# Logits in three turns over the strips instead of two, retrieval sums spread over more of the run, and another order of small work at the first pass

## The diff under test

The logits are made in three turns over the 25 strips: groups 0 and 1 (eight tiles a strip), then group 2 (four tiles a strip), then group 3 (four tiles a strip). So 75 strips are loaded, and 75 high and low parts made, instead of 50; the tiles are still 400. The sums are 26, 26 and 74 in passes 1, 2 and 3, then two for three tiles (162 sums, up to tile 246). Group 2's dense part moves to tiles 100 to 132, group 3's to tiles 160 to 277. In the last pass VectorE's sums wait for the pooled pair before them. In the counting stage and pass 0 the splits of the table, the reciprocals, the rows of the retrieved ids and the end of lanes 0 and 1 take other places; the lanes 2 and 3 and the stores on GpSimd's queue have other indices in the list of batches.

```diff
-PIECES_PASS = {0: (7, ..., 18), 1: (27, 28, 29, 30, 31, 32, 33, 34, 35, 36, 37, 38)}
-PIECES_LOGITS = {2: (58, 60, 62, 64, 66, 67, 68, 69, 71, 73, 75, 77),
-                 3: (102, 104, 106, 108, 163, 164, 165, 166, 168, 170, 172, 174)}
-MIX_LOGITS, SUM_LOGITS, LOW_LOGITS = {2: 79, 3: 176}, {2: 84, 3: 179}, {2: 86, 3: 181}
-ADDS_PASS = (0, 34, 68, 140)
+PIECES_PASS = {0: (7, ..., 18), 1: (28, 29, 30, 31, 33, 34, 35, 36, 37, 38, 39, 40)}
+PIECES_LOGITS = {2: (100, 102, 104, 106, 112, 113, 114, 115, 117, 119, 121, 123),
+                 3: (160, 162, 164, 166, 256, 257, 258, 259, 261, 263, 265, 267)}
+MIX_LOGITS, SUM_LOGITS, LOW_LOGITS = {2: 125, 3: 270}, {2: 130, 3: 275}, {2: 132, 3: 277}
+ADDS_PASS = (0, 26, 52, 126)
...
         free = deque((group, None) for group in range(LANES * lane, GROUPS))
+        free += [(group, ("lane", 1)) for group in range(lane, LANES * lane)]
         free.append((GROUPS, ("low",)))
-        free += [(group, ("lane", 1)) for group in range(lane, LANES * lane)]
...
-    LAST = 2 * NS * HALF_BLOCKS
+    GROUP_BLOCKS = G // P
+    TURNS = 3 * NS
+    STEPS = [(t, j) for t in range(TURNS) for j in range(2 * GROUP_BLOCKS if t < NS else GROUP_BLOCKS)]
+    LAST = len(STEPS)
...
         def adds_by_block(n):
-            return min(len(pl.adds), ADDS_PASS[NG - 1] + max(0, n - 3))
+            return min(len(pl.adds), ADDS_PASS[NG - 1] + max(0, n - 3) * 2 // 3)
...
-                if index == 4:
+                if index == 3:
                     store_lane(0)
                     store_lane(1)
                 for turn in range(turns):
-                    if index == 6 + 2 * turn:
+                    if index == 3 + 2 * turn:
...
-                    if index == 46 + 2 * turn:
+                    if index == 34 + 3 * turn // 2:
...
             prepare_ids(1)
-            make_ret_rows(LANES, NB)
...
-                    if g == 0 and i == 0:
+                    if g == 0 and i == 8:
                         make_recip(0)
-                    if g == 1 and i < LANES:
-                        finish_lane(i)
+                    if g == 0 and i == 10:
+                        make_ret_rows(LANES, NB)
+                    if g == 0 and i in (36, 38):
+                        finish_lane((i - 36) // 2)
...
+                    if g == NG - 1 and i > 0:
+                        wait_pair(dve, g * NP + i - 1)
...
-                if j == 3 and t + 1 < 2 * NS:
+                if j == (3 if t < NS else 1) and t + 1 < TURNS:
                     low_strip(t + 1)
...
-                if q == 124:
-                    act.wait_ge(scale_made, 1)
-                    split_high(0)
-                    split_high(1)
-                    split_high(2)
+                if q in (119, 121, 123):
+                    if q == 119:
+                        act.wait_ge(scale_made, 1)
+                    split_high((q - 119) // 2)
...
-                if j == 2 and t + 1 < 2 * NS:
+                if j == (2 if t < NS else 0) and t + 1 < TURNS:
                     high_strip(t + 1)
...
             def make_logits(n):
-                t, j = divmod(n, HALF_BLOCKS)
-                half = t // NS
+                t, j = STEPS[n]
+                g = group_of_step(t, j)
...
-                if j % 4 == 0:
-                    pe.wait_ge(fused_low, 2 * half + j // 4 + 1)
+                if j % GROUP_BLOCKS == 0:
+                    pe.wait_ge(fused_low, g + 1)
```

More of the change, by code:

```diff
@@ L37 @@
 EXP_BIAS = 127
-PIECES_PASS = {0: (7, 8, 9, 10, 11, 12, 13, 14, 15, 16, 17, 18), 1: (27, 28, 29, 30, 31, 32, 33, 34, 35, 36, 37, 38)}
-PIECES_LOGITS = {2: (58, 60, 62, 64, 66, 67, 68, 69, 71, 73, 75, 77),
-                 3: (102, 104, 106, 108, 163, 164, 165, 166, 168, 170, 172, 174)}
-MIX_PASS, SUM_PASS, LOW_PASS = {0: 20, 1: 40}, {0: 23, 1: 43}, {0: 24, 1: 44}
-MIX_LOGITS, SUM_LOGITS, LOW_LOGITS = {2: 79, 3: 176}, {2: 84, 3: 179}, {2: 86, 3: 181}
-ADDS_PASS = (0, 34, 68, 140)
+PIECES_PASS = {0: (7, 8, 9, 10, 11, 12, 13, 14, 15, 16, 17, 18), 1: (28, 29, 30, 31, 33, 34, 35, 36, 37, 38, 39, 40)}
+PIECES_LOGITS = {2: (100, 102, 104, 106, 112, 113, 114, 115, 117, 119, 121, 123),
+                 3: (160, 162, 164, 166, 256, 257, 258, 259, 261, 263, 265, 267)}
+MIX_PASS, SUM_PASS, LOW_PASS = {0: 20, 1: 42}, {0: 23, 1: 45}, {0: 24, 1: 46}
+MIX_LOGITS, SUM_LOGITS, LOW_LOGITS = {2: 125, 3: 270}, {2: 130, 3: 275}, {2: 132, 3: 277}
+ADDS_PASS = (0, 26, 52, 126)
 class Plan:
@@ L125, in pooling_program, with ended, group_of_step @@
     NS, W = pl.strips, pl.width
-    HALF_BLOCKS = NB // 2
-    LAST = 2 * NS * HALF_BLOCKS
+    GROUP_BLOCKS = G // P
+    TURNS = 3 * NS
+    STEPS = [(t, j) for t in range(TURNS) for j in range(2 * GROUP_BLOCKS if t < NS else GROUP_BLOCKS)]
+    LAST = len(STEPS)
+    def ended(t):
+        return sum(1 for turn, j in STEPS if turn <= t)
+    def group_of_step(t, j):
+        return j // GROUP_BLOCKS if t < NS else t // NS + 1
     with ExitStack() as scope:
@@ L148, in pooling_program @@
         identity = sb("identity", [P, P], F32)
+        last_row_t = sb("last_row_t", [P, 2], F32)
         b_rec_t = sb("b_rec_t", [P, KH], F32)
@@ L181, in pooling_program @@
         scratch_at = side + 3 * NORM_CHUNKS * H * 4
[L182 to L186, removed]
+        columns_i = part_of(counts, scratch_at, P * 4, I32)
+        last_row_i = last_row_t[:, 0:1].bitcast(I32)
+        last_row = last_row_t[:, 1:2]
+        after_lanes = gathered[:, LANES * LANE:].rearrange("p a h -> p (a h)")
+        wrapped = after_lanes[:, 0:NB * K]
+        chunk_i = after_lanes[:, NB * K:2 * NB * K].bitcast(I32)
         w_rec = part_of(counts, 0, 8192, F32).rearrange("p (k n) -> p k n", k=KH)
@@ L357, in load_bias @@
                 if t >= 2:
-                    sp.wait_ge(logits_moved, HALF_BLOCKS * (t - 1))
+                    sp.wait_ge(logits_moved, ended(t - 2))
                 sp.dma_start(bias[:, t % 2], proj_b.rearrange("(a n) -> a n", a=1)[:, c * W:(c + 1) * W]
@@ L405, in _ @@
             store_pool(NG - 1)
-            for t in range(2 * NS):
-                if t + 2 < 2 * NS:
+            for t in range(TURNS):
+                if t + 2 < TURNS:
                     load_strip(t + 2)
-                if t == 11:
+                if t == 17:
                     load_pool(3)
-                if t + 1 < 2 * NS:
+                if t + 1 < TURNS:
                     load_bias(t + 1)
@@ L504, in _ @@
                         gather_lane(3, turn)
-                if index == 44:
+                if index == 33:
                     store_lane(2)
-                if index == 80:
+                if index == 59:
                     store_lane(3)
-                if index == 82:
+                if index == 61:
                     load_ret(0)
-                if index == 126:
+                if index == 110:
                     load_ret(1)
-                if index == 214:
+                if index == 212:
                     load_ret(2)
@@ L641, in scale_out @@
             def scale_out(t):
-                half, c = divmod(t, NS)
+                c = t % NS
+                first, last = (0, 2) if t < NS else (t // NS + 1, t // NS + 2)
                 dve.drain()
-                dve.tensor_scalar(out_scale[:, t % 2], fused_unscale[:, 2 * half:2 * half + 2],
+                dve.tensor_scalar(out_scale[:, t % 2, 0:last - first], fused_unscale[:, first:last],
                                   strip_unscale[:, c:c + 1], None, ALU.mult)
@@ L733, in _ @@
             dve.drain()
-            for n in range(LAST):
-                t, j = divmod(n, HALF_BLOCKS)
+            for n, (t, j) in enumerate(STEPS):
                 r, v = divmod(n, ROWS)
@@ L743, in _ @@
                 dve.scalar_tensor_tensor(rows[:, r % ROW_SLOTS, v], logit_ps[n % BANKS][:, 0:W],
-                                         out_scale[:, t % 2, j // 4:j // 4 + 1], bias[:, t % 2],
+                                         out_scale[:, t % 2, j // GROUP_BLOCKS:j // GROUP_BLOCKS + 1], bias[:, t % 2],
                                          ALU.mult, ALU.add).then_inc(logits_moved, 1)
@@ L747, in _ @@
                     scale_strip(t + 1)
-                if j == 3 and t + 1 < 2 * NS:
+                if j == (3 if t < NS else 1) and t + 1 < TURNS:
                     low_strip(t + 1)
-                    if t + 1 != NS:
+                    if (t + 1) % NS > 0:
                         scale_out(t + 1)
@@ L755, in _ @@
                 dense_step(n, MIX_LOGITS, SUM_LOGITS, LOW_LOGITS)
-                if n == NS * HALF_BLOCKS - 1:
+                if t + 1 in (NS, 2 * NS) and n + 1 == ended(t):
                     dve.drain()
-                    scale_out(NS)
+                    scale_out(t + 1)
                     dve.drain()
@@ L838, in square_strip @@
                 if c >= 2:
-                    act.wait_ge(logits_made, HALF_BLOCKS * (c - 1))
+                    act.wait_ge(logits_made, ended(c - 2))
```

(17 more changed lines are left out.)

## The computation

```python
mask = (sequence_ids != 0)[..., None]
seq_emb = jnp.where(mask, item_embeddings[jnp.clip(sequence_ids - 1, 0)], 0.0)
pooled = seq_emb.sum(axis=1) / jnp.maximum(mask.sum(axis=1), 1)
user_rep = pooled @ W_rec.T + b_rec
retrieved = item_embeddings[retrieved_indices].mean(axis=1)
gate = jax.nn.sigmoid(jnp.concatenate([user_rep, retrieved], axis=1) @ gate_W.T + gate_b)
fused = gate * user_rep + (1.0 - gate) * retrieved
logits = fused @ proj_W.T + proj_b          # 2048 x 12500
```

## Where the time went without the edit

| what | value |
|---|---|
| time, median of 3 runs | 2319.06 us (2318.86 to 2321.26) |
| the profiled execution's own time | 2322.34 us |
| its span in the trace | 2320.6 us |
| mean granted TensorE clock | 0.968 |
| TensorE matmuls busy | 2137.7 us (92%) |
| VectorE busy | 1491.1 us (64%) |
| GpSimd busy | 1142.5 us (49%) |
| first logit tile begins, last one ends | 1137.7 us, about 2316 us |
| 48 logit matmuls (four tiles) in the chain, after the sums have ended | 10.13 us |
| a gate piece (16 records of TensorE) in the chain | 6.87 us |
| TensorE waits for VectorE's emptying of tiles, whole run | 22.8 + 3.6 us |
| TensorE waits for VectorE's keys, 300 to 560 us and 560 to 860 us | 10.3 us and 23.4 us |
| TensorE waits for the first low part of the table (pass 0 begins) | 7.8 us |
| shares of the DMA engines' span: indirect gathers, loads, stores of logits | 34.5% for 218.16 MB, 28.8% for 232.21 MB, 11.9% for 102.41 MB |
| memory traffic, 1500 to 1550 us and 1850 to 1900 us | 305 and 159 GB/s |

### One profiled run, no edit

How to read it: one execution, slowest core, us unless ns; L and a number is a source line. 1 busy time by engine, 2 the same in 40 slices (tenths; PEclk the granted TensorE clock), 3 DMA queues, 4 the chain that set the end, 5 groups by cost and what they waited for, 6 DMA issues and landing times. The chain is left out here.

```text
span 2320.6 us, 31173 instructions
## 1 busy us (share of the span) xinstructions
PE 2137.7 (92%) x12548; PEld 1089.6 (47%) x12548; DVE 1491.1 (64%) x1701; ACT 716.1 (31%) x947; POOL 1142.5 (49%) x830
## 2 busy tenths in 40 slices
PE   5669999987999989999998978998999999999999
PEld 4545554544545544444443433443444444444444
DVE  8998898866878764462786656876625444444343
ACT  6856775443445442232311111211112110011110
POOL 5673541888648887775488874888400000000000
PEclk9779999999999999999999989999999999999999
DMA  9998995999769999897788885988824544444453
GB/s 305 333 201 277 309 323 200 269 249 239 243 211 241 251 235 386 284 339 241 238 299 294 280 282 181 314 294 284 281 85 155 173 165 159 173 164 158 160 173 111
DMA packets 205197, 554.76 MB, mean 239 GB/s; under 512 B 20992, under 2 KB 104192, under 8 KB 201728
## 3 DMA queue, kind: packets, MB, share of 16 engines
q0 software_dynamic: 77632, 218.16, 34.5%
q1 hardware_dynamic: 74624, 232.21, 28.8%
q10 hardware_dynamic: 52800, 102.41, 11.9%
HBM read 416.21 MB, written 136.48 MB: 238 GB/s over the span
## 5 line engine op out<-in xcount | busy, mean ns | idle before, releaser
L950 PE MATMUL pooled_ps<-mid,ring 128*128 128x512 f16 x3136 | 740.6, 385 | 18.9 <-DVE mid L581 7.9
L437 POOL DMA_INDIRECT gathered<-emb,ret_rows x452 | 570.8, 1263 | 215.1 <-issue 132.0
L950 PEld LDWEIGHTS pooled_ps<-mid,ring 128*128 128x128 f16 x3136 | 296.1, 99 | 338.8 <-issue 46.1
L743 DVE SCALAR_TENSOR_TENSOR ring<-pooled_ps,out_scale,counts 128x500 f32<-128x500 f32 x320 | 235.3, 736 | 340.4 <-PE pooled_ps L1023 336.0
L1023 PE MATMUL pooled_ps<-counts,keys 128*128 128x500 f16 x1920 | 426.9, 379 | 28.8 <-DVE ring L743 22.8
L459 POOL DMA_INDIRECT gathered<-emb,ret_rows x184 | 343.9, 1869 | 143.7 <-DVE keys L558 80.0
L1023 PE MATMUL pooled_ps<-counts,mid 128*128 128x500 f16 x1920 | 411.8, 374 | 0.0
L556 DVE TENSOR_TENSOR row_hots<-pair_columns,keys 128x2048 f16<-128x2048 f16 x256 | 312.7, 1222 | 76.2 <-PE count_ps L932 75.4
L932 PE MATMUL count_ps<-keys,row_hots 128*128 128x98 f16 x4096 | 281.7, 225 | 84.9 <-DVE keys L558 69.4
L598 DVE TENSOR_TENSOR gathered<-gathered 128x1024 f32<-128x1024 f32 x196 | 240.4, 1227 | 171.5 <-DMA gathered<-emb,ret_rows 157.6
L932 PEld LDWEIGHTS count_ps<-keys,row_hots 128*128 128x128 f16 x4096 | 251.4, 107 | 166.1 <-DVE keys L558 83.9
(11 more groups left out here) (96 smaller groups left out, 1017.3 us busy)
## 6 DMA issues: line engine op xcount, KB each, us to landing
logits<-ring ACTq DMA_DIRECT2D x100, 1000.0 KB, 6.1
ring<-emb_parts SPq DMA_DIRECT2D x147, 512.0 KB, 5.9
counts<-proj_t SPq DMA_DIRECT2D x50, 1000.0 KB, 5.6
counts<-emb SPq DMA_DIRECT2D x14, 1792.0 KB, 10.6
mid<-emb SPq DMA_DIRECT2D x49, 512.0 KB, 7.6
emb_parts<-ring SPq DMA_DIRECT2D x49, 512.0 KB, 6.6
counts<-proj_b SPq DMA_DIRECT2D x50, 250.0 KB, 3.6
gathered<-emb,ret_rows POOLq DMA_INDIRECT x652, 5.9
```

Source lines behind the costliest of these rows:

```text
L437: pool.indirect_dma_start(slots[group][:, a], None, source, column(block, r * SLOT + a))\
L743: dve.scalar_tensor_tensor(rows[:, r % ROW_SLOTS, v], logit_ps[n % BANKS][:, 0:W], out_scale[:, t % 2, j // 4:j // 4 + 1], bias[:, t % 2], ...
L950: last = pe.matmul(pooled_ps[:, m], ring_v[:, p % RING, c, part, m * P:(m + 1) * P], cvt[:, p % CVT, c], start=(i == 0 and c == 0 and part ...
```

## Timing with the edit

Change in run time: -4.2%.

The kernel after takes 2222.45 us (median, 2221.06 to 2226.83), beside 2319.98 us of the kernel before in the same comparison: a ratio of 0.958, 95% interval 0.9563 to 0.9596. So it is 97.5 us faster; 76 had been forecast. The time lies inside the forecast range.

What follows compares the result with a forecast made beforehand. TensorE was taken to bound the logits, at 10.13 us for four tiles. From 2319 us: minus 60 (logits), 18 (passes 1 and 2) and 4 (pass 0), plus 6 (added strips), gives 2243 us, range 2215 to 2280.

Steps and rivals of the forecast that it cites:

- TensorE bounds the logits, and about 80 us are lost there: Logits: TensorE sets 10.13 us for four tiles; of the stage's 1179 us about 80 are lost, nearly all before 1700 us.
- The cause is GpSimd, a batch takes 3.1 us: Logits: GpSimd needs 3.1 us for a batch of two gathers, while the plan asks for one sum each tile of 2.53.
- 60 of the 80 us of the logits come back: Logits: asking for a batch each 3.8 us and needing the last group 100 tiles later returns 60 us.
- Passes 1 and 2 lose 34 us to keys, 18 return: Passes 1 and 2: waits for rows hold up keys, 34 us; eight sums fewer in each return about 18.
- Splits placed earlier save 4 us at pass 0: Pass 0: splits placed earlier remove some of the 7.8 us wait, saving 4 us.
- The strips of four tiles cost 6 us, DMA just above one: Logits: 25 added strips, tight VectorE and DMA shares just above one up to tile 246, charged 6 us.
- 50 strips starved by 3.5 us each, 2336 us: Logits, slower case: 50 four-tile strips each wait 3.5 us for low part or load, 175 us, about 2336; slower given 0.04.

## Review

### Why the direction was right and the size too small

The main cause of the outcome is the pace at which the kernel asks for retrieval sums, against the pace at which GpSimd can issue their gathers. With that pace alone put back in the logits (one sum for each tile instead of two for three), the kernel after goes from 2222.45 to 2284.64 us; with the old number of sums in the passes (34 instead of 26 in passes 1 and 2, and GpSimd's other gathers placed to match) it goes to 2253.61. Those two are 62 and 31 us, together 93 of the 97.5 gained; by their ratios to the kernel before, each taken in its own comparison (0.9824 and 0.9703 against 0.958), they are 57 and 29. No kernel had both put back, so that they add up is not shown. The link to GpSimd is shown from the other side: in the kernel before, half of the gathers turned into plain loads of as many bytes, nothing else changed, gave 2227.48 us. What the slower pace removes is TensorE's idle time, 34 us in passes 1 and 2 and 55 us in the logits; faster matmuls in the same stages are 22 us more.

- "TensorE bounds the logits, and about 80 us are lost there": right. The stage took 1178 us and takes 1110 now, 13 us above the 1097 that the matmuls and two dense parts sum to.
- "The cause is GpSimd, a batch takes 3.1 us": right in the mechanism, short in the size. In the stage itself 290 gathers were issued in 510 us, 3.5 us for a batch: 3.2 for the issues, as a gather takes 1.31 us there, and 0.3 in which GpSimd waits for VectorE to free the places for new rows. And the gathers are not slow of themselves: one takes 0.95 us when VectorE runs only tiny operations, 1.66 when it starts early in a sum, 2.55 when it starts early in a strip's low part. With the sums halved in length and nothing else changed, the mean gather fell from 1263 to 1126 ns and the kernel from 2323.5 to 2265.8 us. The forecast treated GpSimd and VectorE as two independent queues; a sum waits for the rows of a gather, and a gather for the end of a sum. The Trainium skill states in SBUF — State Buffer, section Who interferes with whom, that a VectorE instruction with two inputs in SBUF contends with a GpSimd instruction that reads SBUF. By that rule, the trace agrees: the gather ends 0.82 us after VectorE's sum does.
- "60 of the 80 us of the logits come back": 67 did, with the short strips included; 55 of them are waits of TensorE that are gone.
- "Passes 1 and 2 lose 34 us to keys, 18 return": this is the term that was sized wrong. The two passes gave back 43.8 us. The forecast counted TensorE's waits for keys, 10.3 and 23.4 us, and let 25 us less of GpSimd's work return about half of them; all of them went, and TensorE's idle time in the two passes fell by 33.9 us. It also named the lower clock and gave it no price: the same matmuls were busy 449.2 us before and 439.3 after, 9.9 us less. In the stretch from 550 to 600 us TensorE was busy 39.5 us at a granted clock of 0.90 for 317 matmuls, and after the change 50 us at 1.00 for 427. A wait cost its own length and then a stretch of matmuls at the lower level.
- "Splits placed earlier save 4 us at pass 0": missed. The wait of 7.8 us for the first low part went, but pass 0 ended 5.5 us later, with waits for keys of 9.6 us in it. Whether the new order causes that is open, as the traces of the two orders, four of each, overlap (388.7 to 393.2 us and 390.2 to 397.7).
- "The strips of four tiles cost 6 us, DMA just above one": the DMA share was indeed 1.02 from 1700 to 1750 us, with VectorE busy 42.4 us of 50, and TensorE still did 239 matmuls there, as many as without sums. The cost in waits of TensorE was one of 2.2 us. That the batches already landed soaked up the rest is likely and not shown.
- Left out of the forecast: VectorE's sums in the last pass now wait for the pooled pair before them. This cost about 8 us in that pass (263.3 us with the wait, 255.5 without); TensorE waited 4.8 us there for ScalarE's widening of counts, which stood behind a dense part's late mix. Without the wait and with the old order at pass 0 the kernel takes 2212.37 us.
- "50 strips starved by 3.5 us each, 2336 us": didn't happen; TensorE waited once for a low part. The figure does not follow from its own terms either: 175 us on top of the forecast 2243 would have been 2418.

### What to carry to other kernels

Where an engine works through a fixed program order, ask for the results of a slow producer no faster than the producer delivers them in that very stretch, and make room by moving the deadline: here the third turn had no gain of its own, it only let the sums run at two for three tiles. Price a wait of TensorE by comparing its stretch with an undisturbed stretch of the same work, not by the idle time alone: here 34 us of idle time in two passes had 10 us of slower matmuls beside them. When the mean of an instruction is well over its minimum, look in the timeline for what runs beside the long ones before taking the mean as its cost.

### What the runs showed of the hardware that was not expected

An indirect DMA issue on GpSimd takes 0.95 us by itself. When it starts during a VectorE operation with two inputs in SBUF it takes the rest of that operation and 0.82 us more: 1.66 us beside a sum of 1.23 us of which 0.84 were left, 2.55 beside a low part of 2.29 us of which 1.73 were left. A sum that starts after the gather doesn't lengthen it: in the kernel before a gather from 1211.36 us took 0.95 although a sum began at 1211.68, and that sum kept its 1.23 us.

A plain load that GpSimd issues is not held up so. In the kernel before with half of the gathers turned into plain loads, one load started 0.13 us after a sum had begun and took 0.56 us, while the gather that followed it, 0.24 us before the sum's end, took 1.10:

```profile
1146.17 1.23 DVE L598 TENSOR_TENSOR gathered<-gathered 128x1024 f32<-128x1024 f32 x1
1146.30 0.56 POOL L438 DMA_DIRECT2D counts<-emb  x1
1147.16 1.10 POOL L436 DMA_INDIRECT counts<-emb,ret_rows  x1 [0.30 <-issue]
```

After an idle time of only 2.5 us TensorE's next matmuls took 0.33 us each over 5.3 us, against 0.21: for 3.4 us of that stretch the granted clock was 0.50, the lower of its two levels of 1.2 and 2.4 GHz, and 1.00 after it.
